# Two column tiles of 64 in place of four of 32 for three small products of a recurrent attention kernel

## What was changed

The product of the output weights with h (`h_uses`), the transpose of the exponentials (`transpose_exp`) and the transpose of the attention (`transpose_attn`) are issued as two products with 64 columns of weights, one for each half of PSUM's partitions, in place of four with 32. All other products keep their tiles.

```diff
+            def half_of(n):
+                return slice(64 * n, 64 * n + 64)
+
             def quadrant(n):
                 return slice(32 * n, 32 * n + 32)
...
-                for q in range(J):
-                    mm(ps_atT[g][quadrant(q), :], wh[:, quadrant(q)], of_h, start=is_last, stop=False,
+                for n in range(2):
+                    mm(ps_atT[g][half_of(n), :], wh[:, half_of(n)], of_h, start=is_last, stop=False,
                        skip_group_check=True)
...
-                for q in range(J):
-                    mm(ps_a[g][quadrant(q), 0:NB], expo[g][:, quadrant(q)], sel, start=True, stop=True,
+                for n in range(2):
+                    mm(ps_a[g][half_of(n), 0:NB], expo[g][:, half_of(n)], sel, start=True, stop=True,
                        skip_group_check=True)
...
-                for q in range(J):
-                    last = mm(ps_atT[g][quadrant(q), :], vs[g][:, quadrant(q)], sel, start=False, stop=True,
+                for n in range(2):
+                    last = mm(ps_atT[g][half_of(n), :], vs[g][:, half_of(n)], sel, start=False, stop=True,
                               skip_group_check=True)
```

## What the kernel has to compute

```python
def attend(h):
    q = h @ Wq.T
    scores = jnp.einsum('bc,bsc->bs', q, context)      # context: 64 x 77 x 128
    alpha = jax.nn.softmax(scores, axis=-1)
    ctx = jnp.einsum('bs,bsc->bc', alpha, context)
    return jnp.tanh(jnp.concatenate([ctx, h], axis=-1) @ Wout.T + b_out)

def step(carry, x_t):
    h, c, attn = carry
    gates = jnp.concatenate([x_t, attn], axis=-1) @ W_ih.T + b_ih + h @ W_hh.T + b_hh
    i, f, g, o = jnp.split(gates, 4, axis=-1)
    c = jax.nn.sigmoid(f) * c + jax.nn.sigmoid(i) * jnp.tanh(g)
    h = jax.nn.sigmoid(o) * jnp.tanh(c)
    attn = attend(h)
    return (h, c, attn), attn
# x = x + scan(step, layernorm(x)); x = x + experts(layernorm(x))
```

## The kernel as it stood

| | before |
|---|---|
| median of three runs | 1202.69 us |
| profiled execution, its own time | 1206.15 us |
| its span in the trace | 1204.4 us |
| TensorE matmul busy | 1137.7 us, 94% of the span, 34490 instructions |
| VectorE / ScalarE / GpSimd busy | 57% / 39% / 20% |
| chain that ended last | PE 85%, DVE 6%, ACT 4%, issue 3%, DMA 1% |
| mean granted TensorE clock | 0.992 |

### Profiler output for the unedited kernel

One profiled execution on the slowest core, in us unless ns is written; L12 is line 12 of the kernel. 1 busy time (PEld: TensorE's weight loads), 2 busy tenths in 40 slices (PEclk: granted clock), 3 DMA queues, 4 the chain that ended last, 5 costly groups with the idle time before them and its releaser, 6 DMA issues.

```text
span 1204.4 us, 76185 instructions
## 1 busy us (share of the span) xinstructions
PE 1137.7 (94%) x34490; PEld 789.5 (66%) x34490; DVE 684.7 (57%) x3223; ACT 474.0 (39%) x1677; POOL 239.7 (20%) x584
## 2 busy tenths in 40 slices
PE   4999999999999999999999999999999999979998
PEld 2667677676677667767677667667767767644443
DVE  4455555555455555555555555555545555439998
ACT  1333333333333333333333333333333333329887
POOL 1011111111111111111111111111111111018997
PEclk9999999999999999999999999999999999979999
DMA  5000000000000000000000000000000000001222
GB/s 225 5 14 13 13 12 13 13 14 11 13 14 13 11 13 13 13 12 13 13 14 13 11 14 13 10 14 13 14 11 13 13 13 11 8 22 45 71 77 73
DMA packets 25459, 28.15 MB, mean 23 GB/s; under 512 B 3248, under 2 KB 20016, under 8 KB 24624
## 3 DMA queue, kind: packets, MB, share of 16 engines
q1 hardware_dynamic: 24416, 21.84, 5.6%
q10 hardware_dynamic: 720, 1.44, 0.3%
HBM read 19.08 MB, written 4.19 MB: 19 GB/s over the span
## 4 chain that ended last, share of the span: by engine, by line
PE 85%; DVE 6%; ACT 4%; issue 3%; DMA 1%; POOL 0%; SPq 0%; POOLq 0%; DVEq 0%
PE bank L753 23%; PE bank L778 19%; PE bank L879 9%; PE bank L733 9%; PE bank L771 8%; PE bank L722 5%; PE bank L725 4%; ACT tg L409 4%; DVE masked L528 3%; DVE aw L541 2%; PE bank L793 1%; PE bank L786 1%; PE bank L742 1%; DMA xa<-in_x_tbd 1%; PE bank L761 1%
## 5 line engine op out<-in xcount | busy, mean ns | idle before, releaser
L778 PE MATMUL bank<-vals,aw 128*2 128x128 f32 (+3 forms) x8192 | 298.7, 273 | 1.4 <-issue 1.4
L753 PE MATMUL bank<-keys,hT 128*8 128x154 f32 (+3 forms) x8192 | 292.0, 294 | 0.0
L753 PEld LDWEIGHTS bank<-keys,hT 128*8 128x8 f32 (+3 forms) x8192 | 202.0, 88 | 60.3 <-DVE hT L548 0.2
L778 PEld LDWEIGHTS bank<-vals,aw 128*8 128x8 f32 (+3 forms) x8192 | 203.2, 88 | 5.8 <-issue 3.6
L404 ACT ACTIVATE expo<-masked,neg_max 128x154 f32<-128x154 f32 x256 | 108.6, 424 | 202.3 <-DVE neg_max L528 202.3
L418 ACT ACTIVATE ctx_attn<-bank,bo 128x32 f32<-128x32 f32 x256 | 73.5, 287 | 279.7 <-PE bank L786 272.1
L557 DVE TENSOR_SCALAR vs<-bank,rden 128x128 f32<-128x128 f32 x256 | 89.9, 351 | 112.0 <-PE bank L778 95.8
L541 DVE TENSOR_TENSOR aw<-bank,cst 128x64 f32<-128x64 f32 x256 | 57.5, 225 | 134.4 <-PE bank L764 134.2
L528 DVE CUSTOM_DVE_ANT_0 masked<-bank,cst 128x154 f32<-128x154 f32 x256 | 81.6, 319 | 75.9 <-PE bank L753 69.8
L326 POOL TENSOR_SCALAR ve<-mv 128x1 f32<-128x1 f32 x64 | 14.2, 221 | 517.6 <-DVE mv L471 517.6
L733 PE MATMUL bank<-wg,ctx_attn 128*32 128x128 f32 x2032 | 112.4, 284 | 4.3 <-issue 1.5
(11 more groups left out here) (101 smaller groups left out, 1629.6 us busy)
## 6 DMA issues: line engine op xcount, KB each, us to landing
ctx_attn<-in_ctx_dup SPq DMA_DIRECT2D x4, 1024.0 KB, 12.6
xb<-in_x_tbd SPq DMA_DIRECT2D x64, 64.0 KB, 1.8
xo<-in_x_tbd SPq DMA_DIRECT2D x16, 256.0 KB, 2.7
out<-res SPq DMA_DIRECT2D x16, 256.0 KB, 2.0
xa<-in_x_tbd SPq DMA_DIRECT2D x63, 64.0 KB, 1.8
wf<-in_w_gates ACTq DMA_DIRECT2D x1, 832.0 KB, 12.0
ew<-in_expert_w SPq DMA_DIRECT2D x1, 512.0 KB, 15.2
bi<-in_b_ih ACTq DMA_DIRECT2D x1, 256.0 KB, 3.6
```

Of the source, the lines that this page charges most:

```text
L753: last = mm(ps_row[g][rows_of(j, width), :], pair_of(hT[g], j * NP + i, i), keys[:, g * J * NP + j * NP + i, :], start=(i == NP - 1), stop ...
L778: last = mm(ps_val[g][rows_of(j, width), :], pair_of(aw[g], j * NP + i, i), vals[:, g * J * NP + j * NP + i, :], start=False, stop=(i == 0 ...
```

## Expected

The prediction took TensorE to bound the recurrence (busy 94% of the span). Changes of tile width, 0.46 us on the chain plus about 0.15 us in each group, made 0.76 us a step, 97 us: 1299 us; forecast 1297 us, range 1240 to 1330.

## Measured

Change in run time: +7.3%.

The changed kernel takes 1289.92 us (median of 4 runs, 1287.95 to 1290.73) against 1201.74 us before (median of 4): a ratio of 1.0731, 95% interval 1.0707 to 1.0756, or 88 us slower. The profiled execution took 1290.73 us; its span is 1288.9 us, the granted clock 0.994 against 0.992.

The account below looks back on a forecast made before the run.

Parts of the forecast that it names:

- Streaming gains nothing: In the three touched groups: four instructions in two 64-column tiles take as long as eight in four 32-column tiles; gain zero.
- A change of width drains the array for about 0.15 us: On TensorE, either side of each touched group: each change costs about 0.15 us, priced from 64 and 32 against 128 columns.
- Exponentials of group 1 and attention of group 0, 0.46 us a step: On the chain: two changes around group 1's exponentials, one before group 0's attention transpose, 0.46 us; the one behind hides.
- Output weights' product, 0.15 us in each group: Output weights' product adds about 0.15 us in each group; the 0.18 us wait before the tails hides half its pair.
- The sum, 0.76 us times 127 steps, 97 us: Whole recurrence: all charged changes of width together cost 0.76 us a step, over 127 steps 97 us, giving 1299 us.
- The strongest way to the other side: 64 against 32 columns does not drain, groups end nanoseconds earlier: about 1199 us; chances: faster 0.05, within half a per cent 0.09.

## Afterwards

### Why the prediction was right, and which terms were off

**The cause.** The change made the kernel 88 us slower (1289.92 against 1201.74 us) because it puts ten changes of column tile width, 32 to 64 and back, into each of 127 steps of a recurrence that TensorE bounds. TensorE stands still at each, unless a wait hides it: about 0.11 us are lost going from 32 to 64 columns, and about 0.18 us more than the group took before until the 32-column work behind it starts. One added product of 64 columns between 32-column neighbours made a step 0.30 us longer than the same product with 32 columns (8.20 and 7.90 us; 1229.71 and 1202.72 us). The same 64-column product ahead of a 64-column neighbour made a step of the changed kernel only 0.11 us longer, where the 32-column product among its like cost 0.05 us. So of the 0.30 us about 0.24 us go with the two switches and 0.06 us with the width itself.

**Streaming gains nothing.** The prediction held that four instructions in two tiles take as long as eight in four. No gain shows: two 64-column groups in a row take 0.12 us for the second one, where eight 32-column instructions took 0.06 us. The widths in themselves are thus a little worse, by some 0.06 us a group, which the prediction had at zero.

**A change of width drains the array for about 0.15 us.** That price was carried over from 64 and 32 against 128 columns, as no trace then showed 64 against 32. A pair costs 0.30 us on the chain (0.11 before and 0.19 behind group 1's exponentials), the size predicted. The halves differ from the 0.15 us each that were carried over, and the 0.30 us hold the 0.06 us of the width; that the whole came out so exactly is in part luck. The Trainium skill (TensorEngine Tiling (Array Packing), Tiling Modes, Key Properties) says that a change of tiling mode, not of the tile alone, drains TensorE. The runs agree, for 64 against 32 columns too: 0.30 us a pair.

**Exponentials of group 1 and attention of group 0, 0.46 us a step.** The trace has 0.11 and 0.19 around the first, and 0.11 ahead of and 0.04 behind the second: 0.45 us. The change behind the attention's transpose hides in the wait for the attention's tanh, as forecast, but for these 0.04 us.

**Output weights' product, 0.15 us in each group.** This is the step that missed, in what it charges more than in its size. Around the places of the two products the trace has 0.20 and 0.21 us, 0.11 us more a step than the 0.30 us of the sum. In group 0 the wait of 0.18 us before the tails of the values was to hide half of the product's pair. With this product alone in 64-column tiles the place grew by 0.03 us only: the wait hides nearly all of it. The cost there is that of the changes around group 0's exponentials, which the prediction put at nothing: with the exponentials alone in 64-column tiles the place grew by 0.16 us, and the wait hid none of it, as what TensorE waits for is itself made from these transposes. In group 1 the product and the attention's transpose, wide both, share one pair of changes: going in costs 0.11 us, the second 64-column group comes 0.07 us later behind the first, and the change behind them falls into the wait for the attention's tanh. Alone, the output weights' product made the step 0.33 us longer (1224.57 us against 1192.40 us), the attention's transpose 0.29 us (1220.95 against 1194.43 us) and the exponentials' 0.45 us (1239.01 against 1194.43 us), together 1.07 us against the 0.85 us of the whole; what is saved is saved in this shared pair (0.45 us as a sum, 0.20 us in the changed kernel).

**The sum, 0.76 us times 127 steps, 97 us.** An undisturbed step grew by 0.86 us, 109 us in all. But the kernel before loses 22.7 us to long steps with issue gaps on TensorE, and the changed kernel has none. 8.70 less the mean of 8.03 us is 0.67 us a step, 85 us, the growth of the span (1288.9 from 1204.4 us). The prediction added its 97 us to the measured time of the kernel before, as if this loss stayed. The two errors, 12 us too little for the changes of width and 23 us not given back, pull against each other and make up, to within 2 us, the 9 us by which the sum (1299 us) was high; the forecast of 1297 us was 7 us high. That two errors nearly cancelled is luck.

**The strongest way to the other side** was that 64 against 32 columns does not drain, with 1199 us. The same added product with 64 and with 32 columns, 0.30 us a step apart, refutes it.

**The long steps of the kernel before.** They come from TensorE's own instructions, which arrive in blocks of 256, one every 3.85 us before and every 4.58 us after. All 35 gaps of 0.25 us and over stand at the same place of a block and end 1.2 to 1.7 us after a block has landed; in no kernel here does TensorE go on at that place sooner than 1.20 us after the landing. In the kernel before the median there is 1.61 us, close to that limit, and in the changed kernel 2.80 us. The losses follow the rate: 22.7 us at 33.8 matmul instructions per us, 4.2 us at 32.6, 0.1 us at 31.0, and of the two kernels with one product more, with the same instructions, the slower one loses 4.2 and the faster 13.8 us. Why some blocks land late is not shown, and no run changed the supply itself. The kernel before and the one with a 32-column product more, at nearly the same rate, lose 22.7 and 13.8 us, each in one profiled execution, so the amount probably varies from run to run, as do the medians of the kernel before in the three sets of runs (1201.74, 1194.43 and 1192.40 us).

### What to carry to other kernels

Count the changes of tile width on TensorE before the instructions: one pair around a group of 0.06 us cost 0.30 us here, where no wait hid it, so a short product belongs in the width of its neighbours, and products of another width belong side by side. A neighbouring pair of widths already in the trace prices it: the gap marked "issue" ahead of a load, with nothing to wait for. A wait hides such a change only if what it waits for is not made from the product that changed. Take the mean of a loop's period and not one clean step for such sums, as a step that gets longer may give back stalls that the average held.

### What was not expected of the hardware

TensorE ran short of instructions: 35 gaps of 0.25 us and over, 18.2 us in all, in a loop of 33.8 matmul instructions per us, each with its weight load, every one of them at the border between two blocks of 256 instructions whose next block had just landed; at 31.6 per us and below there were none that long. Two 64-column groups of 32 rows in a row are 0.12 us apart, against 0.06 us for two in four tiles of 32.
